# Projection stage of a state-space block: per-group scalars copied to a fixed place, and both halves of the heads' products after the first projection

## The chip, the cores and the metric

The kernel runs on one core of one Trainium2 chip. The metric is the time of one execution in microseconds (us), as the median of several runs. TensorE (PE) multiplies matrices, VectorE (DVE) and ScalarE (ACT) work on rows of up to 128 partitions, GpSimd (POOL) helps, SyncE (SP) issues most transfers.

## The reference

A layer with three parts, each added to `x` (64 sequences of 64 tokens, width 512): cross-attention over 128 context rows, a selective state-space block, and a small router with top-8 experts. The change lies in the second part, which is, cut to what matters:

```python
proj = jnp.einsum('bld,pd->blp', hidden_states, in_proj_w)     # gate | x, B, C | dt
conv = conv_bias                                               # depthwise, K = 4 taps in time
for k in range(K):
    conv = conv + pad[:, k:k + L, :] * conv_weight[:, k]
xBC = jax.nn.silu(conv)
...
state = state * dA_t[..., None, None] + dtx_t[..., None] * B_t[:, :, None, :]
y_t = jnp.einsum('bhpn,bhn->bhp', state, C_t)                  # scanned over the 64 tokens
...
y = y + x * D                                                  # skip factors, one for each head
yn = rmsnorm over 512 channels of a group, * norm_weight * silu(gate)
out = jnp.einsum('bli,di->bld', yn, out_proj_w)
```

There are 8 groups (G) of 8 heads. The kernel computes the scan over time as products: for each sequence, B and C give a 64 x 64 matrix, which is weighed by decays and multiplied with the values of each head.

## The kernel before

The program has four stages, one after the other: attention (A), input normalisation and the `dt` values (B), projection and heads (C, from about 0.53 ms to 3.23 ms of the span), and the router (D). The change lies in stage C and in the loading of constants at the start.

Stage C runs 8 groups (`g`) x 8 token tiles of 512 tokens. One tile of one group is a *turn*, `it = g * 8 + j * 2 + par`, written as loops over `g` and `j` with two turns in the body, `par` 0 and `par` 1. I call them even and odd turns. Groups 0 to 6 are a loop on VectorE and on SyncE; the last group is written after it, with the constant `G - 1` in place of the loop's register on VectorE.

Each engine works through its own list in the written order and waits on semaphores. For one turn:

- TensorE (`c_pe_turn`) does ten projections (`project`, L786, 12 matmuls of 512 columns each, into banks 0 to 2 in rotation; `ORDER` mixes six convolution inputs with four gates), the heads' products of the *preceding* turn in two halves (`heads_out`, L801, tiles of 64 x 64, into banks 4, 5 and 6, 7), the sum for a scale (L810), the product of B and C (`cb_product`, L845), four transposes (`turn_x`, L858), the norm's sums (`norm_sums`, L816) and four output products (`out_product`, L834).
- ScalarE (`c_act_turn`) takes a projection from its bank with bias and last tap (`tap`, L934), does `silu` (L939), the gates (L947), the square for the scale (`square_gated`, L911), `act_high` (L267), the square for the norm (`square`, L916), and the skip product (`skip`, L955).
- VectorE (`c_dve_turn`) adds the other three taps (`conv`, L1051, three instructions for each of six inputs), adds the heads' products to `y` (`y_add`, L990), multiplies with the gate (`y_gate`, L996), scans the decays (`scan`, L1064), and does `weigh`, `head_values` (L1057) and `add_out` (L1034).
- GpSimd (`c_pool_turn`) subtracts for the low halves of the next group's weights (`pool_low`, L272) and adds up the squares (L1113, L1115), on which `norm_sums` waits.

`turn_x(0)` waits for `silu(2)`, so for `conv(2)`. The scalars of taps, bias and skip lie in three tensors and are addressed with the group's register, as here for a tap: 

```python
i = g * CT + n
dve.scalar_tensor_tensor(out=o[:, :, s:], in0=h[:, :, 0:SEQ - s], scalar=cw[:, bass.ds(i, 1), tap],
                         in1=o[:, :, s:], op0=ALU.mult, op1=ALU.add).then_inc(c_conv.sem, 1)
```

Of the kernel before, what the change touches and what calls it, by code (L numbers as in the profile page):

```python
# [8 lines left out]
ALU = mybir.AluOpType  # L9
ACT = mybir.ActivationFunctionType  # L10
AX_X = mybir.AxisListType.X

P = 128
BATCH, SEQ, DM = 64, 64, 512
KT = DM // P
PAIRS = BATCH * SEQ // P
TILES = 8
# [4 lines left out]
H, HP, N_ST, G = 64, 64, 128, 8  # L22
HG = H // G
CT = 6
# [28 lines left out]
        return turn * self.per + (n + self.credit)  # L53


def build(nc, x, ctx_in, mask, w_all, w_dt, conv_w, conv_b, dt_bias, a_log, d_skip, norm_w,
          w_router, b_router, e_bias, ident_in, parity_in, eye_in, out, xt_d, da_d, w_d, wo_d):
    x_v = x.rearrange("(n b) s d -> n (b s) d", b=2)
    out_v = out.rearrange("(n b) s d -> (b s) n d", b=2)
# [2 lines left out]
    with ExitStack() as ctx:  # L62
        def sb(name, shape):
            return ctx.enter_context(nc.sbuf_tensor(name, shape, F32))
# [4 lines left out]
        def signal(name, per, credit=0):  # L69
            return Signal(sem(name), per, credit)  # L70
# [7 lines left out]
        eye = sb("eye", [P, TOK])  # L78
        half_neg = sb("half_neg", [P, 4])
        dt_tok = sb("dt_tok", [P, PAIRS, H])  # L80
        cw = sb("cw", [P, (G + 1) * CT, 4])
        cb = sb("cb", [P, G * CT])
        dsk = sb("dsk", [P, G * 4])
        nw = sb("nw", [P, (G + 2) * 4])
        small = sb("small", [P, 64])
        wo_unscale = sb("wo_unscale", [P, G + 1])
# [24 lines left out]
        consts_in = sem("consts_in")  # L111
        N_CONSTS = 16 * 4
        more_in = sem("more_in")
        N_MORE = 16 * 5
        half_set = sem("half_set")
        v_zero = sem("v_zero")
        ones_set = sem("ones_set")
# [69 lines left out]
        def one(v, n):  # L187
            return v[:, bass.ds(n, 1)]
# [58 lines left out]
        def pool_taps(pool, group):  # L247

            pool.wait_ge(w_sc.sem, w_sc.at(group, 4))
            pool.sem_inc(stand, 1)  # L250
            taps = cw[:, bass.ds(group * CT, CT), :]
            pool.tensor_tensor(taps, taps, one(w_unscale, group).unsqueeze(2).broadcast_to([P, CT, 4]), ALU.mult) \
                .then_inc(w_tap.sem, 1)

        def act_scale(act, u, t, group):
# [494 lines left out]
        c_norm = signal("c_norm", 1)  # L750
        c_o = signal("c_o", 4)
        c_tap = signal("c_tap", CT)
        c_silu = signal("c_silu", CT)
        c_gate = signal("c_gate", GATES, GATES)
        c_sq = signal("c_sq", 1)
# [34 lines left out]
        def heads_out(pe, it, half):  # L790
            pe.wait_ge(c_m.sem, c_m.at(it - 1, 2 * half + 2))
            if half == 0:
                pe.wait_ge(c_dtx.sem, c_dtx.at(it - 1, 4))
            else:
                pe.wait_ge(c_acc.sem, c_acc.at(it - 1, 4))
            pe.sem_inc(stand, 1)
            for q2 in range(2):
                q = 2 * half + q2
                for h in range(HG):
                    for b in range(2):  # L800
                        mm = pe.matmul(bank[4 + 2 * half + b][64 * (h % 2):64 * (h % 2) + 64,  # L801
                                                   (h // 2) * P + q2 * SEQ:(h // 2) * P + (q2 + 1) * SEQ],
                                       dtx[64 * b:64 * b + 64, q, h * HP:(h + 1) * HP],
                                       mm_sb[64 * b:64 * b + 64, q, h * SEQ:(h + 1) * SEQ], start=True, stop=True)
            mm.then_inc(c_y.sem, 1)
# [60 lines left out]

        def c_dve_group(dve, g):
            dve.wait_ge(w_tap.sem, w_tap.at(g, 1))
            dve_bound(dve, g + 1, bank[3][:, 256:256 + 2 * TILES])

        def c_act_group(act, g):
            act.wait_ge(w_tap.sem, w_tap.at(g, 1))

        def c_pe_turn(pe, g, j, par):
            it = g * TILES + j * 2 + par
            heads_out(pe, it, 0)
            pe.wait_ge(c_xt[par].sem, c_xt[par].at(g * 4 + j, 16))
            pe.wait_ge(c_wbc.sem, c_wbc.at(g, 16))
            project(pe, it, par, 0)
            heads_out(pe, it, 1)  # L880
            pe.wait_ge(c_wgate.sem, c_wgate.at(g, 16))
            project(pe, it, par, 1)
            project(pe, it, par, 2)
            project(pe, it, par, 3)
            pe.wait_ge(c_wxa.sem, c_wxa.at(g, 16))
            project(pe, it, par, 4)
            total_square(pe, it)
            cb_product(pe, it, g)
            project(pe, it, par, 5)
            project(pe, it, par, 6)  # L890
            turn_x(pe, it, 0)
            norm_sums(pe, it)
            project(pe, it, par, 7)
            pe.wait_ge(c_wxb.sem, c_wxb.at(g, 16))
            project(pe, it, par, 8)
            turn_x(pe, it, 1)
            if par == 1:
                pe.wait_ge(c_wo.sem, c_wo.at(g, 16))
            out_product(pe, it, 0)
            project(pe, it, par, 9)  # L900
            turn_x(pe, it, 2)
            out_product(pe, it, 1)
            out_product(pe, it, 2)
            turn_x(pe, it, 3)
            out_product(pe, it, 3)
# [19 lines left out]
        def c_act_turn(act, g, j, par):  # L925
            it = g * TILES + j * 2 + par

            def tap(n):
                i = g * CT + n
                act.wait_ge(c_proj.sem, c_proj.at(it, PLACE[n] + 1))  # L930
                if n >= 3:
                    act.wait_ge(c_silu.sem, c_silu.at(it, n - 2))
                act.sem_inc(stand, 1)
                act.activation(cv[:, n % 3, :], bank[PLACE[n] % 3][:, :], ACT.Identity, bias=cb[:, bass.ds(i, 1)],  # L934
                               scale=cw[:, bass.ds(i, 1), 3]).then_inc(c_tap.sem, 1)

            def silu(n):
                act.wait_ge(c_conv.sem, c_conv.at(it, 3 * n + 3))
                act.activation(bc[:, n, :] if n < 2 else xs[:, n - 2, :], cv[:, n % 3, :], ACT.Silu) \  # L939
                    .then_inc(c_silu.sem, 1)  # L940

            def gate(n):
                act.wait_ge(c_proj.sem, c_proj.at(it, PLACE[CT + n] + 1))
                if n == 0:
                    act.wait_ge(c_ylo.sem, c_ylo.at(it - 1, 2))
                act.sem_inc(stand, 1)
                act.activation(gs[par][:, n, :], bank[PLACE[CT + n] % 3][:, :], ACT.Silu,  # L947
                               scale=one(w_unscale, g)).then_inc(c_gate.sem, 1)

            def skip(t):  # L950
                act.wait_ge(c_silu.sem, c_silu.at(it, 3 + t))
                if t == 0:
                    act.wait_ge(c_ssum.sem, c_ssum.at(it, 2))
                act.sem_inc(stand, 1)
                act.activation(y[:, t, :], xs[:, t, :], ACT.Copy, scale=dsk[:, bass.ds(g * 4 + t, 1)]).then_inc(c_xd.sem, 1)  # L955

            tap(0)
            silu(0)
            gate(0)
            act_scale(act, it + TILES, j, g + 1)  # L960
            tap(1)
            square_gated(act, it, 1 - par)
            gate(1)
            act_high(act, it + TILES)
            silu(1)
            square(act, it)
            tap(2)
            silu(2)
            gate(2)
            tap(3)  # L970
            y_high(act, it, 1 - par)
            silu(3)
            gate(3)
            skip(0)
            tap(4)
            skip(1)
            silu(4)
            tap(5)
            skip(2)
            silu(5)  # L980
            skip(3)
            act_square(act, it + 2 * TILES, j * 2 + par, j, g + 2)
# [54 lines left out]
        def c_dve_turn(dve, g, j, par, tail=False):  # L1037
# [1 line left out]
            u = j * 2 + par  # L1039

            def conv(n):
                i = g * CT + n
                h = bank[PLACE[n] % 3][:, :].rearrange("p (b t) -> p b t", t=SEQ)
                o = cv[:, n % 3, :].rearrange("p (b t) -> p b t", t=SEQ)
                for tap in range(3):
                    s = 3 - tap
                    if tap == 0:
                        dve.wait_ge(c_tap.sem, c_tap.at(it, n + 1))
                    else:
                        dve.wait_ge(c_conv.sem, c_conv.at(it, 3 * n + tap))  # L1050
                    dve.scalar_tensor_tensor(out=o[:, :, s:], in0=h[:, :, 0:SEQ - s], scalar=cw[:, bass.ds(i, 1), tap],  # L1051
                                             in1=o[:, :, s:], op0=ALU.mult, op1=ALU.add).then_inc(c_conv.sem, 1)

            def head_values(t):
# [12 lines left out]
            def weigh(q):  # L1067
                if q == 0:
# [3 lines left out]
                dve.tensor_tensor(m, m, bank[3][:, q * SEQ:(q + 1) * SEQ].unsqueeze(1).broadcast_to([P, HG, SEQ]),  # L1072
                                  ALU.mult).then_inc(c_m.sem, 1)

            y_add(dve, it, 0)
            conv(0)
            y_add(dve, it, 1)
            y_gate(dve, it, 1 - par)
            scan(0)
# [343 lines left out]
        def _(sp):  # L1423
# [4 lines left out]
                sp.dma_start(dst, src).then_inc(consts_in, 16)  # L1428
            load_x(sp, 1)
            load_ctx(sp, 1, 1, first=True)  # L1430
            for dst, src in ((eye[:, :], eye_in), (cw[:, :, :], conv_w), (cb[:, :], conv_b), (dsk[:, :], d_skip),
                             (nw[:, :], norm_w)):
                sp.dma_start(dst, src).then_inc(more_in, 16)
            load_square(sp, 0, first=True)
            load_split(sp, 0, first=True)
# [445 lines left out]
```

## Time and profile before

| what | value |
|---|---|
| median of 3 runs | 3357.9 us (3356.06 to 3358.88) |
| the profiled execution's own time | 3354.55 us |
| its span, first to last instruction | 3352.8 us |
| PE busy over the span | 3202.8 us (96%) |
| DVE busy | 2744.2 us (82%) |
| ACT busy | 1928.7 us (58%) |
| POOL busy | 918.5 us (27%) |
| mean granted TensorE clock | 0.987 of 2.4 GHz |

Busy time adds up recorded instructions of an engine. Times of a row in the trace are counted from the first instruction of the span. A row of the timeline merges equal instructions that follow one another; the time in square brackets is how long the engine stood idle just before, and what ended that. Matmul ends are modelled, so the distance between two starts is the better measure of what TensorE needs.

### The profile page before, as it was taken

The numbers are of one execution on the slowest core, as the hardware profiler recorded it, in microseconds if no ns is written. First come the engines' busy times: TensorE is split into PE (matmuls) and PEld (weight loads), VectorE is DVE, ScalarE is ACT, GpSimd is POOL, SyncE is SP. The second block draws the span as 40 slices with busy tenths as digits, with TensorE's granted clock in tenths as the row PEclk, the third lists the DMA queues.
The fourth block names the chain that finished last, engine by engine and source line by source line (L and its number), as shares of the span: only waits on it lengthen the run. The fifth ranks groups of instructions, "written<-read, shape, count | busy, mean of one in ns | idle before, by whom it ended". The sixth has DMA issues, their size and how long they took to land. (4 is left out here: it accounts for less than half of the span.)

```text
span 3352.8 us, 79869 instructions
## 1 busy us (share of the span) xinstructions
PE 3202.8 (96%) x27988; PEld 1738.4 (52%) x27988; DVE 2744.2 (82%) x4063; ACT 1928.7 (58%) x2938; POOL 918.5 (27%) x683
## 2 busy tenths in 40 slices
PE   7878878999999999999999999999999999999997
PEld 5656644555555555555555555555555555555553
DVE  8998997888888888888888888888888888888877
ACT  7898885555555555555555555555555555555556
POOL 7788822111111111111111211121112111111114
PEclk9999989999999999999999999999999999999998
DMA  2222143223323232234222423342223323332202
GB/s 81 61 79 70 46 156 99 82 81 90 119 83 83 89 120 83 83 89 120 83 83 83 127 83 83 83 127 83 83 83 114 95 80 80 114 95 83 70 28 101
DMA packets 141143, 299.51 MB, mean 89 GB/s; under 512 B 15008, under 2 KB 60704, under 8 KB 131872
## 3 DMA queue, kind: packets, MB, share of 16 engines
q1 hardware_dynamic: 138912, 290.44, 29.5%
q0 software_dynamic: 2176, 8.39, 0.8%
q8 instruction: 28, 0.46, 0.1%
q14 instruction: 27, 0.22, 0.0%
HBM read 247.93 MB, written 50.86 MB: 89 GB/s over the span
## 5 line engine op out<-in xcount | busy, mean ns | idle before, releaser
L786 PE MATMUL bank<-work 128*128 128x512 f16 x7680 | 1712.7, 379 | 0.0
L786 PEld LDWEIGHTS bank<-work 128*128 128x128 f16 x7680 | 736.5, 98 | 860.0 <-issue 1.6
L1051 DVE SCALAR_TENSOR_TENSOR work<-bank,cw,work 128x488 f32<-128x488 f32 (+2 forms) x1152 | 840.9, 730 | 201.6 <-ACT work L934 136.4
L834 PE MATMUL bank<-work 128*128 128x512 f16 x3120 | 706.2, 379 | 0.0
L939 ACT ACTIVATE work<-work 128x512 f32<-128x512 f32 x384 | 241.5, 629 | 723.9 <-DVE work L1051 723.4
L272 POOL TENSOR_TENSOR work<-work 128x896 f16<-128x896 f32 x72 | 162.5, 2258 | 1757.4 <-ACT work L267 1757.4
L934 ACT ACTIVATE work<-bank,cb,cw 128x512 f32<-128x512 f32 x384 | 297.3, 774 | 559.5 <-PE bank L786 559.5
L834 PEld LDWEIGHTS bank<-work 128*128 128x128 f16 x3120 | 305.6, 98 | 326.0 <-issue 1.6
L1064 DVE TENSOR_TENSOR_SCAN work<-work,eye 128x512 f32<-128x512 f32 x256 | 410.1, 1623 | 0.0
L1034 DVE SCALAR_TENSOR_TENSOR acc<-bank,work,acc 128x512 f32 (+1 forms) x260 | 194.2, 747 | 208.6 <-PE bank L834 208.3
L405 POOL TENSOR_TENSOR work<-work,small 128x1024 f32<-128x1024 f32 x128 | 242.6, 1897 | 58.1 <-DVE small L394 57.8
L1057 DVE TENSOR_TENSOR work<-bank,dt_tok 128x512 f32<-128x512 f32 x256 | 174.3, 681 | 80.6 <-PE bank L858 80.6
L1113 POOL TENSOR_TENSOR work<-work 128x1024 f32<-128x1024 f32 x64 | 202.5, 3164 | 5.5 <-ACT work L916 1.9
L955 ACT ACTIVATE work<-work,dsk 128x512 f32<-128x512 f32 x256 | 182.5, 713 | 10.5 <-ACT work L939 6.6
L990 DVE TENSOR_TENSOR work<-work,bank 128x512 f32<-128x512 f32 x260 | 166.4, 682 | 17.6 <-PE bank L801 16.0
L378 DVE SCALAR_TENSOR_TENSOR work<-bank,work 128x512 f32<-128x512 f32 x256 | 164.0, 682 | 19.1 <-PE bank L366 18.3
L947 ACT ACTIVATE work<-bank,w_unscale 128x512 f32<-128x512 f32 x256 | 172.7, 675 | 2.4 <-PE bank L786 0.5
L424 PE MATMUL bank<-ident,work 128*128 128x128 f32 x1024 | 146.3, 288 | 22.1 <-ACT work L411 12.3
L1072 DVE TENSOR_TENSOR work<-work,bank 128x512 f32<-128x512 f32 x256 | 167.4, 679 | 0.0
L1018 DVE SCALAR_TENSOR_TENSOR work<-work 128x1024 f16<-128x1024 f32 x130 | 160.7, 1278 | 1.7 <-ACT work L923 1.7
L858 PE MATMUL bank<-ident,work 128*128 128x128 f32 x1024 | 156.6, 275 | 5.4 <-ACT work L939 5.4
L801 PEld LDWEIGHTS bank<-work 64*64 64x64 f32 x8320 | 134.1, 135 | 52.2 <-issue 51.9
(150 smaller groups left out, 3363.9 us busy)
## 6 DMA issues: line engine op xcount, KB each, us to landing
work<-in_w_all SPq DMA_DIRECT2D x154, 448.0 KB, 4.5
work<-xt SPq DMA_DIRECT2D x64, 1024.0 KB, 4.8
work<-da SPq DMA_DIRECT2D x128, 512.0 KB, 6.9
w_split<-work SPq DMA_DIRECT2D x72, 320.0 KB, 7.1
work<-w_split SPq DMA_DIRECT2D x24, 512.0 KB, 4.3
wo_split<-work SPq DMA_DIRECT2D x72, 128.0 KB, 7.4
acc<-in_x SPq DMA_DIRECT2D x32, 256.0 KB, 3.1
work<-w_split SPq DMA_DIRECT2D x8, 1024.0 KB, 5.9
```

The source lines that it names most:

```text
L405: pool.tensor_tensor(heads, heads, low_of(half, part).unsqueeze(2).broadcast_to([P, 8, T_CTX]), ALU.subtract) \
L786: mm = pe.matmul(b[:, :], w_g[:, w_part, n, k, :], xT[:, par, x_part, k, :], start=s == 0, stop=s == len(steps) - 1)
L834: mm = pe.matmul(bank[6 + q % 2][:, :], yn[:, y_part, t, q * P:(q + 1) * P], w_o[:, w_part, t, :], start=s == 0, stop=s == len(steps) - 1)
L934: act.activation(cv[:, n % 3, :], bank[PLACE[n] % 3][:, :], ACT.Identity, bias=cb[:, bass.ds(i, 1)], scale=cw[:, bass.ds(i, 1), 3]).then_i ...
L939: act.activation(bc[:, n, :] if n < 2 else xs[:, n - 2, :], cv[:, n % 3, :], ACT.Silu) \
L947: act.activation(gs[par][:, n, :], bank[PLACE[CT + n] % 3][:, :], ACT.Silu, scale=one(w_unscale, g)).then_inc(c_gate.sem, 1)
L955: act.activation(y[:, t, :], xs[:, t, :], ACT.Copy, scale=dsk[:, bass.ds(g * 4 + t, 1)]).then_inc(c_xd.sem, 1)
L1034: dve.scalar_tensor_tensor(out=a, in0=bank[6 + q % 2][:, :], scalar=rs[:, q:q + 1], in1=a, op0=ALU.mult, op1=ALU.add).then_inc(c_acc.sem, 1)
L1051: dve.scalar_tensor_tensor(out=o[:, :, s:], in0=h[:, :, 0:SEQ - s], scalar=cw[:, bass.ds(i, 1), tap], in1=o[:, :, s:], op0=ALU.mult, op1=A ...
L1057: dve.tensor_tensor(dtx[:, :, t * P:(t + 1) * P].rearrange("p q (h c) -> p q h c", c=HP), bank[4 + t % 2][:, :].rearrange("p (q h c) -> p ...
L1064: dve.tensor_tensor_scan(mm_sb[:, q, :], da[:, q, :], eye[:, :], 0.0, ALU.mult, ALU.add) \
L1113: pool.tensor_tensor(y[:, 0:2, :], y[:, 0:2, :], y[:, 2:4, :], ALU.add).then_inc(c_ssum.sem, 1)
```

## The change

Taps, biases and skip factors come from the host as one array, `[P, 9 groups, 34]`, with one DMA into `con` in place of three DMAs into `cw`, `cb` and `dsk`. `pool_taps` scales the taps in `con`. At the start of each group VectorE copies the 34 columns of that group to `now`, and all uses (`tap`, `conv`, `skip`) read `now` at an address that is constant in the program. ScalarE waits for that copy at the start of a group. In a turn, TensorE does the first projection, then both halves of `heads_out`, then the second projection; before, it did half 0, the first projection, half 1. VectorE does `conv(0)` ahead of `y_add(0)` and `y_add(1)`; before, it lay between the two.

```diff
+        con = sb("con", [P, G + 1, CT * 4 + CT + 4])
+        now = sb("now", [P, CT * 4 + CT + 4])
...
-        N_MORE = 16 * 5
+        N_MORE = 16 * 3
...
         def c_dve_group(dve, g):
             dve.wait_ge(w_tap.sem, w_tap.at(g, 1))
+            dve.sem_inc(stand, 1)
+            dve.wait_ge(c_xd.sem, c_xd.at(g * TILES - 1, 4))
+            dve.tensor_copy(now[:, :], con[:, bass.ds(g, 1), :].rearrange("p o n -> p (o n)")).then_inc(c_now.sem, 1)
+            dve.wait_ge(c_now.sem, c_now.at(g, 1))
+            dve.sem_inc(stand, 1)
             dve_bound(dve, g + 1, bank[3][:, 256:256 + 2 * TILES])

         def c_act_group(act, g):
-            act.wait_ge(w_tap.sem, w_tap.at(g, 1))
+            act.wait_ge(c_now.sem, c_now.at(g, 1))
+            act.sem_inc(stand, 1)

         def c_pe_turn(pe, g, j, par):
             it = g * TILES + j * 2 + par
-            heads_out(pe, it, 0)
             pe.wait_ge(c_xt[par].sem, c_xt[par].at(g * 4 + j, 16))
             pe.wait_ge(c_wbc.sem, c_wbc.at(g, 16))
             project(pe, it, par, 0)
+            heads_out(pe, it, 0)
             heads_out(pe, it, 1)
...
-                act.activation(cv[:, n % 3, :], bank[PLACE[n] % 3][:, :], ACT.Identity, bias=cb[:, bass.ds(i, 1)],
-                               scale=cw[:, bass.ds(i, 1), 3]).then_inc(c_tap.sem, 1)
+                act.activation(cv[:, n % 3, :], bank[PLACE[n] % 3][:, :], ACT.Identity, bias=now[:, CT * 4 + n:CT * 4 + n + 1],
+                               scale=now[:, 4 * n + 3:4 * n + 4]).then_inc(c_tap.sem, 1)
...
-                    dve.scalar_tensor_tensor(out=o[:, :, s:], in0=h[:, :, 0:SEQ - s], scalar=cw[:, bass.ds(i, 1), tap],
+                    dve.scalar_tensor_tensor(out=o[:, :, s:], in0=h[:, :, 0:SEQ - s], scalar=now[:, 4 * n + tap:4 * n + tap + 1],
...
+            conv(0)
             y_add(dve, it, 0)
-            conv(0)
             y_add(dve, it, 1)
             y_gate(dve, it, 1 - par)
```

What stands where is shown next as rows of the two programs: source line, instruction, result and sources, and its size. `ISA` and `REGISTER_ALU` rows are the sequencer's own work (registers and waits).

TensorE before, start of an even turn; L801 are the heads' products, L786 the projections:

```order
L793 REGISTER_ALU
L801 MATMUL bank<-work 64x64 x32
L877 ISA
L878 ISA
L782 ISA
L786 MATMUL bank<-work 128x512 x12
L795 REGISTER_ALU
L801 MATMUL bank<-work 64x64 x32
L786 MATMUL bank<-work 128x512 x24
```

TensorE of the change, same place (heads' products at L802, projections at L787):

```order
L884 ISA
L783 ISA
L787 MATMUL bank<-work 128x512 x12
L792 ISA
L794 REGISTER_ALU
L802 MATMUL bank<-work 64x64 x32
L796 REGISTER_ALU
L802 MATMUL bank<-work 64x64 x32
L787 MATMUL bank<-work 128x512 x24
```

The first projection has moved ahead, and the two halves stand next to each other.

VectorE before, start of an even turn; L990 is `y_add`, L1051 the taps of `conv`:

```order
L987 ISA
L990 TENSOR_TENSOR work<-work,bank 128x4x2x64 x2
L1048 ISA
L1051 ISA
L1051 SCALAR_TENSOR_TENSOR work<-bank,cw,work 128x8x61
L1050 ISA
L1051 ISA
L1051 SCALAR_TENSOR_TENSOR work<-bank,cw,work 128x8x62
L1050 REGISTER_ALU
L1051 ISA
L1051 SCALAR_TENSOR_TENSOR work<-bank,cw,work 128x8x63
L985 REGISTER_ALU
```

VectorE of the change, same place (`conv` at L1056, `y_add` at L996):

```order
L1056 SCALAR_TENSOR_TENSOR work<-bank,now,work 128x8x61
L1055 ISA
L1056 SCALAR_TENSOR_TENSOR work<-bank,now,work 128x8x62
L1055 REGISTER_ALU
L1056 SCALAR_TENSOR_TENSOR work<-bank,now,work 128x8x63
L991 ISA
L993 ISA
L996 TENSOR_TENSOR work<-work,bank 128x4x2x64 x2
L991 REGISTER_ALU
L996 TENSOR_TENSOR work<-work,bank 128x4x2x64 x2
```

The convolution stands first, and the row `L1051 ISA` ahead of each of its instructions is gone.

VectorE before, the first convolution of an odd turn:

```order
L1048 ISA
L1051 SCALAR_TENSOR_TENSOR work<-bank,cw,work 128x8x61
L1050 ISA
L1051 SCALAR_TENSOR_TENSOR work<-bank,cw,work 128x8x62
L1050 REGISTER_ALU
L1051 SCALAR_TENSOR_TENSOR work<-bank,cw,work 128x8x63
```

Here, before the change too, no row `L1051 ISA` stands ahead of the instructions; in the last group neither the even nor the odd turns have one.

## Rows read from the trace of the kernel before

**Rows 1.** Stretch, length, busy us of PE, PEld, DVE, ACT, POOL; clock, DMA.

```profile
600.00:3200.00 2600.00, 2594.54 (x20820) 1340.58 (x20819) 2103.23 (x2868) 1354.18 (x1961) 482.41 (x265) 1.00 0.31 91
```

**Rows 2.** Waits of TensorE in that stretch: total us, times, longest.

```profile
PE bank L858 <- ACT work L939: 5.4, 27, 0.2
```

**Rows 3.** TensorE timeline (start, us, engine, line), an odd turn, then an even one.

```profile
1578.00 1.16 PE L801 MATMUL bank<-work 64*64 64x64 f32 x64
1579.09 2.76 PE L786 MATMUL bank<-work 128*128 128x512 f16 x12
1581.78 1.16 PE L801 MATMUL bank<-work 64*64 64x64 f32 x64
1582.88 10.53 PE L786 MATMUL bank<-work 128*128 128x512 f16 x48
...
1599.26 0.60 PE L858 MATMUL bank<-ident,work 128*128 128x128 f32 x4
1599.70 0.95 PE L816 MATMUL bank<-work 128*128 128x1 f32 x8
...
1620.04 1.16 PE L801 MATMUL bank<-work 64*64 64x64 f32 x64
...
1641.74 0.65 PE L858 MATMUL bank<-ident,work 128*128 128x128 f32 x4 [0.18 <-ACT work L939]
...
1662.80 1.16 PE L801 MATMUL bank<-work 64*64 64x64 f32 x64
```

**Rows 4.** TensorE timeline, starts of an even and the next turn, last group.

```profile
2976.75 1.16 PE L801 MATMUL bank<-work 64*64 64x64 f32 x64
...
3018.80 1.16 PE L801 MATMUL bank<-work 64*64 64x64 f32 x64
```

**Rows 5.** Line L1051 in the even turn of rows 3: ns min/median/max.

```profile
L1051 DVEq FUSED_REGOPS  x18: 57/60/81, 1625.0 to 1657.1; - x18
```

**Rows 6.** VectorE timeline, the odd turn of rows 3.

```profile
1582.81 2.27 DVE L1051 SCALAR_TENSOR_TENSOR work<-bank,cw,work 128x488 f32<-128x488 f32 x3 [2.21 <-ACT work L934]
1584.99 1.28 DVE L990 TENSOR_TENSOR work<-work,bank 128x512 f32<-128x512 f32 x2
1586.31 2.29 DVE L996 TENSOR_TENSOR work<-work 128x2048 f32<-128x2048 f32 x1
```

**Rows 7.** VectorE timeline, the even turn of rows 3.

```profile
1628.84 2.29 DVE L996 TENSOR_TENSOR work<-work 128x2048 f32<-128x2048 f32 x1
```

**Rows 8.** ScalarE timeline, `silu(2)` of the odd turn.

```profile
1598.00 0.63 ACT L939 ACTIVATE work<-work 128x512 f32<-128x512 f32 x1 [2.54 <-DVE work L1051]
```

**Rows 9.** Timeline of the second and third scan, odd turn.

```profile
1591.82 1.21 DVE L1064 TENSOR_TENSOR_SCAN work<-work,eye 128x512 f32<-128x512 f32 x1
1592.94 2.85 DVE L1064 TENSOR_TENSOR_SCAN work<-work,eye 128x512 f32<-128x512 f32 x1
```

**Rows 10.** GpSimd timeline, odd turn, then one row of the even.

```profile
1592.66 2.06 POOL L272 TENSOR_TENSOR work<-work 128x896 f16<-128x896 f32 x1 [12.66 <-ACT work L267]
1594.87 3.08 POOL L1113 TENSOR_TENSOR work<-work 128x1024 f32<-128x1024 f32 x1
1598.03 1.29 POOL L1115 TENSOR_TENSOR work<-work 128x512 f32<-128x512 f32 x1
...
1634.85 2.63 POOL L272 TENSOR_TENSOR work<-work 128x896 f16<-128x896 f32 x1 [32.59 <-ACT work L267]
```

**Rows 11.** TensorE timeline up to 1539.82, half 1 of another turn.

```profile
1539.01 1.02 PE L801 MATMUL bank<-work 64*64 64x64 f32 x53
```

**Rows 12.** Timeline of the end of stage C, TensorE, then VectorE.

```profile
3229.05 2.20 PE L801 MATMUL bank<-work 64*64 64x64 f32 x128
...
3230.28 2.48 DVE L990 TENSOR_TENSOR work<-work,bank 128x512 f32<-128x512 f32 x4 [0.29 <-PE bank L801]
```

**Rows 13.** VectorE timeline, first turn of a group.

```profile
1538.43 1.28 DVE L990 TENSOR_TENSOR work<-work,bank 128x512 f32<-128x512 f32 x2 [0.22 <-issue]
1540.28 0.72 DVE L1051 SCALAR_TENSOR_TENSOR work<-bank,cw,work 128x488 f32<-128x488 f32 x1 [0.56 <-ACT work L934]
```

More of the change, by code:

```diff
@@ L53, in at, with build @@
         return turn * self.per + (n + self.credit)
-def build(nc, x, ctx_in, mask, w_all, w_dt, conv_w, conv_b, dt_bias, a_log, d_skip, norm_w,
+def build(nc, x, ctx_in, mask, w_all, w_dt, per_group, dt_bias, a_log, norm_w,
           w_router, b_router, e_bias, ident_in, parity_in, eye_in, out, xt_d, da_d, w_d, wo_d):
@@ L80, in build @@
         dt_tok = sb("dt_tok", [P, PAIRS, H])
-        cw = sb("cw", [P, (G + 1) * CT, 4])
-        cb = sb("cb", [P, G * CT])
-        dsk = sb("dsk", [P, G * 4])
+        con = sb("con", [P, G + 1, CT * 4 + CT + 4])
+        now = sb("now", [P, CT * 4 + CT + 4])
         nw = sb("nw", [P, (G + 2) * 4])
@@ L250, in pool_taps @@
             pool.sem_inc(stand, 1)
-            taps = cw[:, bass.ds(group * CT, CT), :]
-            pool.tensor_tensor(taps, taps, one(w_unscale, group).unsqueeze(2).broadcast_to([P, CT, 4]), ALU.mult) \
+            taps = con[:, bass.ds(group, 1), 0:CT * 4]
+            pool.tensor_tensor(taps, taps, one(w_unscale, group).unsqueeze(2).broadcast_to([P, 1, CT * 4]), ALU.mult) \
                 .then_inc(w_tap.sem, 1)
@@ L752, in build @@
         c_tap = signal("c_tap", CT)
+        c_now = signal("c_now", 1)
         c_silu = signal("c_silu", CT)
@@ L928, in tap @@
             def tap(n):
-                i = g * CT + n
                 act.wait_ge(c_proj.sem, c_proj.at(it, PLACE[n] + 1))
@@ L954, in skip @@
                 act.sem_inc(stand, 1)
-                act.activation(y[:, t, :], xs[:, t, :], ACT.Copy, scale=dsk[:, bass.ds(g * 4 + t, 1)]).then_inc(c_xd.sem, 1)
+                act.activation(y[:, t, :], xs[:, t, :], ACT.Copy, scale=now[:, CT * 5 + t:CT * 5 + t + 1]).then_inc(c_xd.sem, 1)
             tap(0)
@@ L1041, in conv @@
             def conv(n):
-                i = g * CT + n
                 h = bank[PLACE[n] % 3][:, :].rearrange("p (b t) -> p b t", t=SEQ)
@@ L1430, in _ @@
             load_ctx(sp, 1, 1, first=True)
-            for dst, src in ((eye[:, :], eye_in), (cw[:, :, :], conv_w), (cb[:, :], conv_b), (dsk[:, :], d_skip),
-                             (nw[:, :], norm_w)):
+            for dst, src in ((eye[:, :], eye_in), (con[:, :, :], per_group), (nw[:, :], norm_w)):
                 sp.dma_start(dst, src).then_inc(more_in, 16)
@@ L1857 @@
         "w_dt": k_major(w[-H:][None])[0],
-        "conv_w": np.pad(channel_tiles(a["L0_attn_conv_weight"]), ((0, 0), (0, CT), (0, 0))),
-        "conv_b": channel_tiles(a["L0_attn_conv_bias"][:, None])[:, :, 0],
+        "per_group": np.pad(np.concatenate([
+            channel_tiles(a["L0_attn_conv_weight"]).reshape(P, G, CT * 4),
+            channel_tiles(a["L0_attn_conv_bias"][:, None]).reshape(P, G, CT),
+            np.repeat(a["L0_attn_D"], HP).reshape(G, 4, P).transpose(2, 0, 1)], 2), ((0, 0), (0, 1), (0, 0))),
         "dt_bias": a["L0_attn_dt_bias"][:, None], "a_log": a["L0_attn_A_log"][:, None],
-        "d_skip": np.repeat(a["L0_attn_D"], HP).reshape(G * 4, P).T,
         "norm_w": np.pad(a["L0_attn_norm_weight"].reshape(G * 4, P).T, ((0, 0), (0, 8))),
```

## The prediction, made before the changed kernel ran

> **What bounds the kernel now.** I read the busy times first, then the waits, then TensorE's timeline turn by turn. In stage C TensorE is busy in 2594.54 of 2600 us at the full 2.4 GHz, VectorE in 2103 us [rows 1]. So only two things can shorten the stage: less for TensorE to do, or fewer gaps in it. The list of waits shows one regular gap: 27 times the transposes of `turn_x(0)` wait for ScalarE's `silu` [rows 2]. TensorE's timeline shows what that is worth. An odd turn runs from 1578.00 to 1620.04, 42.04 us; the even turn behind it to 1662.80, 42.76 us [rows 3]. The even turn has the wait. In the last group an even turn takes 3018.80 - 2976.75 = 42.05 us [rows 4]: there it has none. One wait with what follows it (weights not loaded ahead, the norm's sums late) thus costs 0.71 us, and 27 of them 27 x 0.71 = 19.2 us.
>
> What is late is VectorE. In an even turn each tap has a register instruction of 57 to 81 ns directly ahead of it, 18 in a turn [rows 5]; the two programs' rows show it as `L1051 ISA`, behind the wait, and an odd turn and the last group have none. `y_gate` starts 8.31 us behind the turn's first row in an odd turn (1586.31), 8.80 in an even one (1628.84) [rows 3, 6, 7], and `conv(2)`, `silu(2)` and the transposes stand behind it.
>
> From here on I count from the moment at which TensorE is free for a turn, 0.10 us ahead of its first L801 row: twelve matmuls need 12 x (10.53 - 2.76)/36 = 2.59 us, and 1579.09 + 2.59 = 1581.68, where L801 starts only at 1581.78 [rows 3]. So the odd turn's zero is 1577.90, and its parts are: `conv(0)` 4.91, `y_add(1)` 7.09, `y_gate` 8.41 [rows 6]; `silu(2)` 20.10 [rows 8]; transposes 21.36, norm's sums 21.80 [rows 3].
>
> **The change, part by part.**
>
> *Fixed addresses.* The register rows ahead of the taps are gone in even turns, so VectorE there runs as in an odd one, and the 27 waits go: -19.2 us. The last group of this same trace is the test of it. ScalarE and VectorE lose a few register instructions more, off TensorE's path, counted as nothing.
>
> *Heads' products together.* Before, a turn has two short runs of 64 x 64 products, each with projections or output products on both sides. Each costs 0.10 us to enter (above) and something to leave: 53 of its 64 instructions have started within 0.81 us [rows 11], about 0.0153 us each, so 64 take 0.98, but the next projection starts 1.10 behind (1582.88 - 1581.78) [rows 3]. That leaves 0.12. Joined, one entry and one exit go: 0.22 us. The stage's end has the joined form already: 128 in 2.20 us against 1.16 for 64 [rows 3, 12], so the second half adds 1.04 in place of 1.10, a saving of 0.06 beside the entry; there it may still have waited for the last `add_out`. Bounds: 0.16 and 0.22 a turn; I take 0.22, since behind a whole projection that `add_out` is long done. 64 x 0.22 = 14.1 us. If the entry were paid again between the halves, nothing would be left: that is the lower end.
>
> The Trainium skill ("TensorEngine Tiling (Array Packing)", Key Properties) says that a change of the tiling mode drains TensorE. Two of four such changes in a turn go. By that rule the join saves two drains a turn, and the trace's 0.10 and 0.12 us agree with there being one at each end.
>
> *VectorE's new order.* `y_add(0)` used to fill the wait for `conv(0)`; now it stands behind it, 1.3 us more on the path. In return the first projection needs no heads ahead of it: it ends at 2.59 in place of 3.78 (1581.68 - 1577.90). `conv(0)` started 1.13 behind that end (1582.81), so now at 3.72. Its taps take 2.18 (1584.99 - 1582.81) [rows 6], to 5.90. The four additions of both `y_add` take 2.48 and a wait of 0.04 when they stand together, as at the stage's end [rows 12]: `y_gate` at 8.42, against 8.41 in an odd turn and 8.90 in an even one. The heads' products are done by 4.8, so `y_add` doesn't wait. All behind it keeps its distance: `silu(2)` at 20.11, done 0.63 later [rows 8] and seen by TensorE, with an estimated 0.13 for the signal, at 20.87; TensorE is at `turn_x(0)` at 21.36 - 0.22 = 21.14. No wait, 0.27 us to spare.
>
> *GpSimd.* The norm's sums wait for L1115, which ended at 1598.03 + 1.29 = 1599.32, that is 21.42 [rows 10]; with the same 0.13 or so for the signal, 21.55, and 21.56 with the order above. TensorE gets there at 21.80 - 0.22 = 21.58. This is the tightest place: all but nothing to spare, and each further 0.1 us costs 6.4. I take off 1 us for turns in which it is late.
>
> GpSimd and VectorE also block each other. The third scan takes 2.85 us, the second 1.21 [rows 9]. L272 starts at 1592.66, inside the second scan, and ends at 1594.72, 1.69 behind that scan's end at 1593.03; the third scan ends 1.21 behind L272's end, within 0.15 us [rows 9, 10]. So they take turns: scan, L272, scan, L1113. The order holds as long as L272 is ready after the second scan's start. From `y_gate`'s start that scan is 5.51 us away (1591.82 - 1586.31) [rows 6, 9], L272 6.01 in an even turn (1634.85 - 1628.84) [rows 7, 10]. Both hang on `y_gate`, so the change keeps the order with 0.50 us to spare, and the third scan's loss stays as it is.
>
> *Start of a group.* The copy of 34 columns, with waits both ways, is some 0.35 us by the small operations there (idle 0.22 ahead of `y_add`) [rows 13]. Before, VectorE then did `y_add(0)` and idled 0.56 until `conv(0)` at 1540.28. Now it is ready at 1538.43 + 0.35 = 1538.78 and the tap arrives at 1540.28 - 1.19 = 1539.09. Hidden, with 0.3 us to spare; uncovered it would be 8 x 0.35 = 3 us. What queues behind the copy is the bound of the next group's weights, needed a turn later. ScalarE waits for the copy, but its first tap comes over 1 us later.
>
> *Constants at the start.* Two DMA issues fewer; VectorE's wait for them lies behind other work. Bounds 0 to 1 us less; I take 0.
>
> Sum against the profiled execution: 3354.55 - 19.2 - 14.1 + 1 = 3322.3 us; 33 rounded, off the runs' median, which is 3.35 above that execution: 3357.9 - 33 = 3325 us.
>
> **The rivals.**
>
> *A, the join is given back.* The heads' entry is paid between the halves, or GpSimd's sums and VectorE hold TensorE at its old pace. Every turn then takes the 42.05 us of an odd one: only the 19.2 stay, 3357.9 - 19.2 = 3338.7 us. For it: the 0.02 us to spare at the norm's sums. Against: the stage's end, where joined halves are shorter.
>
> *B, more than counted.* GpSimd's chain starts at ScalarE, whose square can start a little sooner now that its second tap comes 0.2 us sooner; nothing waits, and the start gains 1 us: 0.22 in full plus some 0.05 of small gaps a turn, 3357.9 - 19.2 - 14.1 - 3.2 - 1 = 3320, down to 3316.
>
> *C, slower: the order at the shared port turns over.* If the second scan comes more than 0.50 us later against L272, then L272 goes first (1.69), then the second scan (1.21), then L1113 takes the port (2.16, from the third scan's end at 1595.79 to its own at 1597.95), then the third scan (1.21) [rows 9, 10]: it ends 6.27 behind L272's start in place of 3.13 (1595.79 - 1592.66). 3.14 less the 0.27 to spare is 2.87 us a turn: 64 x 2.87 - 33 = 151 more, 3509 us. The mere doubling of `y_add(0)` (1.3 us) isn't enough for it, since both sides follow `y_gate`. The Trainium skill ("SBUF — State Buffer", SBUF: two separate sides) has the rule: the pair of ports is an exclusive lock, and whoever starts first keeps it for the whole instruction. The rows agree (2.85 against 1.21 us).
>
> *D, the addresses don't matter,* and the even turns wait on for another reason: -14.1 less what the wait swallows, 3344 to 3358. Against it stands the last group.
>
> **How the numbers follow.** Forecast 0.45 (3321 to 3332), A 0.26, B 0.14, C 0.04, D 0.06, and 0.05 for a small loss elsewhere. The range 3315 to 3343 takes in forecast, A and B with 0.85 and leaves a little of each for their edges. A measurement of this kernel can tell about 0.2%, 6.7 us. All of forecast, A and B and half of D are faster by more: 0.90; same 0.05; slower 0.05.
>
> **What the profile after would show.** Even and odd turns of equal length, near 41.83 us. No L1051 register rows; no regular wait at `turn_x(0)`. One L801 row of 128 in a turn, about 2.15 us. `y_gate` 8.4 us behind the turn's start. Third scan still 2.85 us. Wrong would be: a regular wait of TensorE at the norm's sums or at the transposes, turns of 42.05, or a second scan that is the long one.

## The result and the profile after

| | before | changed |
|---|---|---|
| median | 3356.98 us (3355.52 to 3358.88) | 3326.16 us (3321.82 to 3327.79) |
| profiled execution, its own time | 3354.55 us | 3321.82 us |
| its span | 3352.8 us | 3320.0 us |
| TensorE clock over the span | 0.987 | 0.99 |

The ratio is 0.9909, with a 95% interval of 0.9896 to 0.9921. The forecast was 3325 us, the chance of faster 0.90. In the medians the change brings 30.8 us, in the profiled executions 32.7.

The long stretch of stage C, same columns as [rows 1], of the changed kernel:

```profile
600.00:3170.00 2570.00, 2570.00 (x20819) 1343.69 (x20818) 2097.82 (x2875) 1358.76 (x1962) 487.10 (x265) 1.00 0.32 92
```

TensorE is recorded as busy without a break. Its list of waits for this stretch is empty; the 27 waits of [rows 2] are gone. What is left is on its weight loads (PEld, the loading of a matrix into the array ahead of the product that uses it), whose list of waits reads (total us, times, longest):

```profile
PEld bank L802 <- issue: 26.3, 62, 0.4
PEld bank L859 <- issue: 1.0, 6, 0.2
PEld bank L817 <- DVE work L1018: 0.8, 5, 0.2
```

The timeline of TensorE in one turn, to be held against [rows 3]:

```profile
1606.59 2.75 PE L787 MATMUL bank<-work 128*128 128x512 f16 x12
1609.27 2.10 PE L802 MATMUL bank<-work 64*64 64x64 f32 x128
1611.31 10.53 PE L787 MATMUL bank<-work 128*128 128x512 f16 x48
...
1627.69 0.60 PE L859 MATMUL bank<-ident,work 128*128 128x128 f32 x4
1628.13 1.03 PE L817 MATMUL bank<-work 128*128 128x1 f32 x8
1629.02 5.34 PE L787 MATMUL bank<-work 128*128 128x512 f16 x24
...
1651.14 2.10 PE L802 MATMUL bank<-work 64*64 64x64 f32 x128
```

From 1609.27 to 1651.14 are 41.87 us; the turn before it, which is of the other parity, takes 41.86. The first projection starts at 1606.59, which is the turn's zero. It ends at 1609.18; the heads' products enter 0.09 us later and take 2.04 us until the next projection. Before, two runs took 2 x (0.10 + 1.10) = 2.40 us; now it is 2.13. The sums for the norm start at 1628.13 and the next projection 0.89 us behind them; in an odd turn before it was 0.81.

VectorE in the same turn, against [rows 6, 7, 9]:

```profile
1610.28 2.27 DVE L1056 SCALAR_TENSOR_TENSOR work<-bank,now,work 128x488 f32<-128x488 f32 x3 [2.55 <-ACT work L940]
1612.47 2.47 DVE L996 TENSOR_TENSOR work<-work,bank 128x512 f32<-128x512 f32 x4
1614.97 2.29 DVE L1002 TENSOR_TENSOR work<-work 128x2048 f32<-128x2048 f32 x1
...
1620.48 3.98 DVE L1069 TENSOR_TENSOR_SCAN work<-work,eye 128x512 f32<-128x512 f32 x2
```

`y_gate` (L1002) starts 8.38 us behind the turn's zero. The second and third scan still need 3.98 us together. GpSimd, against [rows 10]:

```profile
1621.09 2.29 POOL L272 TENSOR_TENSOR work<-work 128x896 f16<-128x896 f32 x1 [32.05 <-ACT work L267]
1623.34 3.27 POOL L1118 TENSOR_TENSOR work<-work 128x1024 f32<-128x1024 f32 x1
1626.69 1.29 POOL L1120 TENSOR_TENSOR work<-work 128x512 f32<-128x512 f32 x1
```

L272 comes 0.61 us behind the second scan's start at 1620.48. L1120 ends at 1627.98, 0.15 us ahead of TensorE's sums: nothing to spare, as forecast. L1118 and L1120 are its two additions, L1113 and L1115 before.

### The profile page after: what moved, and what is told of

Its sections match the earlier page's. It is cut to its first block and busy times, and to the rows that moved or that the text cites. A ratio compares the mean times of both kernels' runs of the same rounds, so it can differ in the third digit from the quotient of the medians.

```text
span 3320.0 us, 79088 instructions
## 1 busy us (share of the span) xinstructions
PE 3173.9 (96%) x27988; PEld 1737.2 (52%) x27988; DVE 2738.3 (82%) x4071; ACT 1933.1 (58%) x2938; POOL 924.5 (28%) x683
## 5 line engine op out<-in xcount | busy, mean ns | idle before, releaser
L787 PE MATMUL bank<-work 128*128 128x512 f16 x7680 | 1712.6, 379 | 0.0
L787 PEld LDWEIGHTS bank<-work 128*128 128x128 f16 x7680 | 741.8, 99 | 869.3 <-issue 2.2
L1056 DVE SCALAR_TENSOR_TENSOR work<-bank,now,work 128x488 f32<-128x488 f32 (+2 forms) x1152 | 840.4, 729 | 174.5 <-ACT work L940 146.8
L272 POOL TENSOR_TENSOR work<-work 128x896 f16<-128x896 f32 x72 | 162.4, 2255 | 1729.1 <-ACT work L267 1729.1
L940 ACT ACTIVATE work<-bank,now 128x512 f32<-128x512 f32 x384 | 297.9, 776 | 492.7 <-PE bank L787 492.2
L1118 POOL TENSOR_TENSOR work<-work 128x1024 f32<-128x1024 f32 x64 | 209.2, 3268 | 0.3 <-ACT work L923 0.3
L961 ACT ACTIVATE work<-work,now 128x512 f32<-128x512 f32 x256 | 182.5, 713 | 7.6
L378 DVE SCALAR_TENSOR_TENSOR work<-bank,work 128x512 f32<-128x512 f32 x256 | 163.9, 681 | 18.6 <-PE bank L366 17.8
L424 PE MATMUL bank<-ident,work 128*128 128x128 f32 x1024 | 146.5, 288 | 21.3 <-ACT work L411 11.7
L1024 DVE SCALAR_TENSOR_TENSOR work<-work 128x1024 f16<-128x1024 f32 x130 | 160.6, 1277 | 1.7 <-ACT work L930 1.7
L996 DVE TENSOR_TENSOR work<-work,bank 128x512 f32<-128x512 f32 x260 | 160.5, 678 | 0.3 <-PE bank L802 0.3
L394 DVE TENSOR_REDUCE small<-work 128x8 f32<-128x1024 f32 x128 | 156.2, 1220 | 4.4
L859 PEld LDWEIGHTS bank<-ident,work 128*128 128x128 f32 x1024 | 128.0, 141 | 49.5 <-issue 1.0
```

Source lines behind the costliest of these rows:

```text
L787: mm = pe.matmul(b[:, :], w_g[:, w_part, n, k, :], xT[:, par, x_part, k, :], start=s == 0, stop=s == len(steps) - 1)
L961: act.activation(y[:, t, :], xs[:, t, :], ACT.Copy, scale=now[:, CT * 5 + t:CT * 5 + t + 1]).then_inc(c_xd.sem, 1)
L1118: pool.tensor_tensor(y[:, 0:2, :], y[:, 0:2, :], y[:, 2:4, :], ALU.add).then_inc(c_ssum.sem, 1)
```

## The experiments

All times are medians. Each ratio is against runs of the kernel before on the same chip, whose medians were 3356.07 us (for each part alone, VectorE's order and the first run on GpSimd's order), 3355.79 (whose register instructions, `pool_low` last and the changed kernel again), 3356.13 (the two short delays and the join on TensorE) and 3354.53 (the chained delay).

### Each part alone

Fixed addresses alone: the changed kernel with both engines' old order.

```diff
+            heads_out(pe, it, 0)
             pe.wait_ge(c_xt[par].sem, c_xt[par].at(g * 4 + j, 16))
...
             project(pe, it, par, 0)
-            heads_out(pe, it, 0)
             heads_out(pe, it, 1)
...
+            y_add(dve, it, 0)
             conv(0)
-            y_add(dve, it, 0)
             y_add(dve, it, 1)
```

> The change's fixed addresses alone: copy to a fixed place, TensorE's and VectorE's order as before. My theory: the 27 or so waits of TensorE at turn_x(0) in even turns come from the register instruction ahead of each tap on VectorE. They go; even and odd turns both take 42.05 us and the time falls by about 19 us, to 3338 us (ratio 0.994). The rival, that the waits come from the place of the heads' products: even turns still take 42.76 us and the time stays within 3 us of before.

Measured: 3337.48 us, ratio 0.9947 (0.9934 to 0.9961), 18.6 us faster. TensorE's starts, both halves of two successive turns:

```profile
1610.84 1.16 PE L802 MATMUL bank<-work 64*64 64x64 f32 x64
1614.63 1.16 PE L802 MATMUL bank<-work 64*64 64x64 f32 x64
1652.89 1.16 PE L802 MATMUL bank<-work 64*64 64x64 f32 x64
```

42.05 us a turn, and no wait of TensorE in the stretch. The rival is out.

The new order alone, on the kernel before: the two moves above the other way round, with `cw`, `cb` and `dsk` as they were.

> The change's order alone (first projection, then both halves of the heads; conv(0) ahead of both y_add), with taps addressed by register as before. My theory: the two parts do not add up. In an even turn VectorE reaches y_gate at 2.59 + 0.42 + 0.94 + 2.43 + 2.52 = 8.90 us, as before, so TensorE still stands at turn_x(0) and an even turn keeps its 42.76 us; only the odd turns and the last group fall to 41.87. That is 36 x 0.18 = 6.5 us, to about 3350.5 us. The rival, that the parts add: the join takes 0.19 us off every turn, 12 us, to 3345 us.

Measured: 3349.65 us, ratio 0.9981 (0.9972 to 0.999), 6.4 us faster. Turns of 42.76, 41.88 and 42.74 us follow each other. So the parts do not add: 18.6 + 6.4 = 25.0 us, and together they bring 30.8. TensorE's waits show how the even turns lose:

```profile
PE bank L845 <- ACT work L939: 6.4, 27, 0.3
PE bank L858 <- ACT work L939: 5.4, 27, 0.2
```

The gap at the transposes stays, and a second one appears ahead of it, at the product of B and C, where TensorE now arrives sooner than `silu(1)`. What TensorE saves in an even turn it waits away.

### Whose register instructions

Fixed addresses on VectorE only, then on ScalarE only, both in the old order. For the first, ScalarE reads `con` with the group's register, in `tap` (shown) and in `skip`; for the second, VectorE does, in `conv`.

```diff
-                act.activation(..., bias=now[:, CT * 4 + n:CT * 4 + n + 1],
-                               scale=now[:, 4 * n + 3:4 * n + 4])
+                act.activation(..., bias=con[:, bass.ds(g, 1), CT * 4 + n],
+                               scale=con[:, bass.ds(g, 1), 4 * n + 3])
...
```

> Old order on all engines; VectorE's taps read the fixed place, ScalarE's taps, biases and skips are addressed by register. My theory: of the register instructions only those ahead of VectorE's taps matter; ScalarE's delay conv(0) of an even turn by 0.23 us, which leaves silu(2) 0.2 us ahead of TensorE. Even turns take 42.05 us, the time is 3338 us, as with both fixed. The rival, that ScalarE's register instructions matter: some 28 x 0.3 = 8 us are lost, 3346 us.

> Old order; ScalarE reads the fixed place, VectorE's taps are addressed by register. My theory: nine taps of VectorE stand ahead of silu(2), 0.08 us each, so silu(2) comes 0.7 us later than in an odd turn and TensorE waits some 0.2 us at turn_x(0); with what follows an even turn takes 42.3 to 42.6 us, and the time is 3345 to 3352 us. The rival (ScalarE's register instructions are the cause): 3338 us.

Measured: VectorE only 3338.04 us, ratio 0.995 (0.9936 to 0.9964), no wait of TensorE, which is all that both together bring. ScalarE only 3348.42 us, ratio 0.9982 (0.9973 to 0.9991). At `turn_x(0)` the weight loads wait for ScalarE 27 times, 11.7 us in all, against 11.8 before; of TensorE itself 6 waits are left of the 27. Its even turns take 42.50 us, the first of a group 42.72 to 42.74. The latter are 0.14 above what I expected, the time is within it. The first row and `silu(2)` of an even turn, then `silu(2)` of the even turn of [rows 3] in the kernel before, whose first row is at 1620.04:

```profile
1618.06 1.16 PE L802 MATMUL bank<-work 64*64 64x64 f32 x64
...
1638.73 0.63 ACT L945 ACTIVATE work<-work 128x512 f32<-128x512 f32 x1 [3.19 <-DVE work L1056]
```

```profile
1640.98 0.63 ACT L939 ACTIVATE work<-work 128x512 f32<-128x512 f32 x1 [3.19 <-DVE work L1051]
```

They are 20.67 us apart here and 20.94 before, against 20.00 in an odd turn of either. So the nine taps ahead of `silu(2)` put it back by 0.07 us each, and ScalarE's register instructions by 0.27 more. The cause of the wait is the instruction ahead of VectorE's taps; ScalarE's ones add a part, 7.4 us of the time, only while VectorE's are there.

### VectorE's order

> The changed kernel, but VectorE does y_add(0) ahead of conv(0) again. My theory: y_add(0) then waits for the first half of the heads (about 3.9 us behind the turn's zero), conv(0) starts at 5.2 in place of 3.7 and y_gate at about 8.7 in place of 8.4; TensorE waits for that at the norm's sums, about 0.3 us a turn: 41.87 + 0.3 = 42.17 us, some 19 us slower than the changed kernel, 3345 us. The rival, that VectorE's order has nothing to do with it because TensorE bounds the turn: 41.87 us, 3326 us.

Its edit is the VectorE move alone:

```diff
+            y_add(dve, it, 0)
             conv(0)
-            y_add(dve, it, 0)
             y_add(dve, it, 1)
```

Measured: 3346.24 us, ratio 0.997 (0.996 to 0.9981), turns of 42.17 to 42.23 us, the last of a group 42.32. VectorE's timeline shows it standing idle for the heads where it could have done `conv(0)`:

```profile
1620.42 1.28 DVE L996 TENSOR_TENSOR work<-work,bank 128x512 f32<-128x512 f32 x2 [2.89 <-PE bank L802]
1621.62 2.27 DVE L1056 SCALAR_TENSOR_TENSOR work<-bank,now,work 128x488 f32<-128x488 f32 x3
```

TensorE's sums for the norm then start 19.17 us behind its heads' products in place of 18.86 (1628.13 - 1609.27). Without the move on VectorE the join costs 9 us against fixed addresses alone, though TensorE itself has less to do.

### Delays of known size

To see how tight the path over VectorE is, I put memsets of free bank columns between the first scan and `conv(1)` of the changed kernel: one of 240 columns, twelve of 20.

```diff
             scan(0)
+            for at in range(272, 512, 20):
+                dve.memset(bank[3][:, at:at + 20], 0.0)
             conv(1)
```

> The changed kernel with one more VectorE operation in each turn, a memset of 240 columns of a bank that nobody reads, between the first scan and conv(1); about 0.3 us. Nothing of the result changes. My theory: the second scan still starts ahead of L272 (0.50 us to spare, 0.2 left), so the order at the shared port stays and the delay goes into the norm's sums as it is: turns of about 42.2 us, 3326 + 64 x 0.3 = 3345 us. The rival, that VectorE has room to spare because TensorE bounds the turn: 3326 us.

> The same with twelve memsets of 20 columns each, together about 1.0 us, more than the 0.50 us to spare. My theory: L272 now goes ahead of the second scan, L1118 ahead of the third, and conv(2) comes some 3 us later, not 1: turns of 44.5 to 45.2 us, some 3500 to 3540 us. The rival, a delay that is only added up: turns of 42.9 us, 3390 us.

Measured: 3343.0 us, ratio 0.996 (0.9945 to 0.9976), and 3347.8 us, ratio 0.9975 (0.9965 to 0.9984). The dose of the second was wrong: the twelve memsets overlap. From `y_gate` to the second scan are 5.51 us in the changed kernel, 5.75 and 5.86 in these two. So the delays are 0.24 and 0.35 us, and the turns, 42.11 and 42.22 us, are longer than 41.87 by just those amounts. What waits is TensorE at the norm's sums: they start 19.08 and 19.19 us behind the heads' products, 0.22 and 0.33 later than in the changed kernel. The second one's rows:

```profile
1621.40 2.10 PE L802 MATMUL bank<-work 64*64 64x64 f32 x128
...
1640.59 1.05 PE L817 MATMUL bank<-work 128*128 128x1 f32 x8
```

```profile
1627.10 2.29 DVE L1002 TENSOR_TENSOR work<-work 128x2048 f32<-128x2048 f32 x1
...
1632.96 3.98 DVE L1069 TENSOR_TENSOR_SCAN work<-work,eye 128x512 f32<-128x512 f32 x2
1633.21 2.65 POOL L272 TENSOR_TENSOR work<-work 128x896 f16<-128x896 f32 x1 [32.03 <-ACT work L267]
```

L272 comes 0.25 us behind the second scan: the order has not turned. A path with nothing to spare is shown, rival C is not tested. For that, four memsets, each waiting for the one before:

```diff
+        c_idle = signal("c_idle", 4)
...
             scan(0)
+            for k in range(4):
+                dve.memset(bank[3][:, 272:512], 0.0).then_inc(c_idle.sem, 1)
+                dve.wait_ge(c_idle.sem, c_idle.at(it, k + 1))
+                dve.sem_inc(stand, 1)
             conv(1)
```

> The two delays before were 0.24 and 0.35 us by their traces (small memsets overlap), both below the 0.50 us at which the order at the shared port should turn, and each came back one for one in the turn. Here four memsets of 240 columns stand between the first scan and conv(1), each waiting for the one before, together about 1 us. Nothing of the result changes. My theory: L272 goes ahead of the second scan and L1120 ahead of the third; conv(2) comes about 2.7 us later than in the changed kernel: turns near 44.6 us, some 3500 us. The rival, one for one: turns of about 42.9 us, 3390 us.

Measured: 3428.7 us, ratio 1.0225 (1.0208 to 1.0242), turns of 43.40 to 43.60 us. Neither. Its VectorE and GpSimd rows (the inserted lines shift the numbers: L1003 is `y_gate`, L1057 `conv`, L1123 GpSimd's first addition):

```profile
1615.03 2.29 DVE L1003 TENSOR_TENSOR work<-work 128x2048 f32<-128x2048 f32 x1
...
1620.47 2.27 DVE L1057 SCALAR_TENSOR_TENSOR work<-bank,now,work 128x488 f32<-128x488 f32 x3 [0.22 <-DVE bank L1087]
1622.66 2.56 DVE L1070 TENSOR_TENSOR_SCAN work<-work,eye 128x512 f32<-128x512 f32 x2
```

```profile
1621.15 1.88 POOL L272 TENSOR_TENSOR work<-work 128x896 f16<-128x896 f32 x1 [12.40 <-ACT work L267]
1625.28 2.35 POOL L1123 TENSOR_TENSOR work<-work 128x1024 f32<-128x1024 f32 x1 [2.26 <-ACT work L924]
```

The second scan is 7.63 us behind `y_gate` in place of 5.51, a delay of 2.12 us (twice what I had aimed at); added up one for one that would be turns of 43.99 us. The order did turn, L272 runs first. But it starts beside `conv(1)`, and neither takes longer for it (1.88 us and 2.27), and is over by 1623.03; the two scans behind it take 2.56 us, not 3.98. And L1123 doesn't come between them, because ScalarE's square (L924) is late as well. So the turned order gives 1.4 us back. What costs here is another wait, of TensorE:

```profile
1623.55 0.69 PE L847 MATMUL bank<-work 128*64 128x64 f32 x16 [1.54 <-ACT work L946]
```

The product of B and C waits for `silu(1)`, behind the delayed `conv(1)`. It starts 14.22 us behind the heads' products (L803 at 1609.33) in place of 12.61, 1.61 later. The norm's sums no longer lose their 0.08, and this turn is 1.53 us longer than 41.87.

### GpSimd's order

> The changed kernel, but GpSimd does pool_low (L272) behind the two additions for the norm's sums and not ahead of them. My theory: in the changed kernel TensorE's sums start within 0.15 us of the end of GpSimd's second addition in every turn and lose about 0.08 us; with L272 out of the way the additions end over 1 us sooner, the third scan takes 1.2 us in place of 2.85, and a turn takes 41.87 - 0.08 = 41.79 us, 5 us less, 3321 us. The rival: L272 then blocks the fourth scan, something later on VectorE is late instead, and the turn is no shorter than 41.87.

```diff
         def c_pool_turn(pool, it):
-            pool_low(pool, it + TILES)
             pool.wait_ge(c_sq.sem, c_sq.at(it, 1))
...
             pool.tensor_tensor(sq, y[:, 0, :], y[:, 1, :], ALU.add).then_inc(c_ssum.sem, 1)
+            pool_low(pool, it + TILES)
             pool.wait_ge(c_rms.sem, c_rms.at(it, 1))
```

Measured: 3341.26 us, ratio 0.9958 (0.9945 to 0.9972), turns of 42.14 to 42.18 us, the last of a group 42.30: the rival was right. The timeline of the end of its turn, all engines:

```profile
1627.54 2.33 DVE L1069 TENSOR_TENSOR_SCAN work<-work,eye 128x512 f32<-128x512 f32 x2
...
1630.99 2.27 DVE L1056 SCALAR_TENSOR_TENSOR work<-bank,now,work 128x488 f32<-128x488 f32 x3 [1.12 <-ACT work L940]
...
1634.03 1.89 POOL L272 TENSOR_TENSOR work<-work 128x896 f16<-128x896 f32 x1
...
1634.57 2.43 DVE L1069 TENSOR_TENSOR_SCAN work<-work,eye 128x512 f32<-128x512 f32 x1
```

The two scans need 2.33 us now, but of the 1.65 gained VectorE waits 1.12 for ScalarE's third tap, and the fourth scan takes 2.43 us in place of 1.21, beside L272. `conv(4)` is late and `turn_x(2)` waits for `silu(4)` behind it: 61 times in the list of waits, 39.1 us on the weight loads.

So `pool_low` goes last in the turn, where only `y_low` is beside it:

```diff
             pool.tensor_tensor(rr, ms, half_neg[:, :], ALU.pow).then_inc(c_r.sem, 1)
+            pool_low(pool, it + TILES)
```

> The changed kernel, but GpSimd does pool_low (L272) as its last work of a turn, behind the power for the norm. The run before (pool_low right behind the sums' additions) took the 0.08 us at the norm's sums away but blocked the fourth scan and made turn_x(2) wait. My theory: here L272 meets only y_low, 0.7 us, and VectorE still reaches conv(4) within the 0.49 us that turn_x(2) has to spare; a turn takes 41.87 - 0.08 = 41.79 us and the kernel 3321 us, 5 us less than the changed one. The rival: VectorE's conv(4) is late again and a turn takes 41.9 to 42.2 us.

Measured: 3318.42 us (3318.02 to 3323.07), ratio 0.9897 (0.9881 to 0.9912). The changed kernel, beside it on the same chip:

> The changed kernel as it is, for a comparison on the same chip. Both theories: 3326 us, turns of 41.87 us.

3323.57 us (3322.45 to 3327.78), ratio 0.991 (0.9895 to 0.9926), turns of 41.87 us. The version with `pool_low` last is 5.2 us ahead in the medians; the ratios' intervals overlap, but the traces agree with it in each turn: 64 x 0.08 = 5.1 us. Its rows:

```profile
1605.58 2.10 PE L802 MATMUL bank<-work 64*64 64x64 f32 x128
...
1647.37 2.10 PE L802 MATMUL bank<-work 64*64 64x64 f32 x128
```

```profile
1624.44 0.95 PE L817 MATMUL bank<-work 128*128 128x1 f32 x8
1625.25 5.34 PE L787 MATMUL bank<-work 128*128 128x512 f16 x24
...
1626.75 1.89 POOL L272 TENSOR_TENSOR work<-work 128x896 f16<-128x896 f32 x1
1627.77 3.14 DVE L1024 SCALAR_TENSOR_TENSOR work<-work 128x1024 f16<-128x1024 f32 x2
```

41.79 us a turn, the sums back at 0.81 us, `y_low` (L1024) 0.67 us longer, which nobody waits for. This kernel beats both.

### What the join is worth on TensorE

In the kernel with `pool_low` last VectorE and GpSimd have time to spare: TensorE waits for neither, with the halves together or apart. So the two orders differ by TensorE's own work alone. The edit is that of the first experiment, on the kernel with `pool_low` last.

> The kernel with pool_low last, but TensorE's and VectorE's order of before: the two halves of the heads' products apart, at the two sides of the first projection. There VectorE and GpSimd have time to spare, so the difference is what the join is worth on TensorE alone. My theory: an entry of 0.10 and an exit of 0.12 to 0.17 more in each turn, 42.05 us against 41.79, so 3318 + 64 x 0.26 = 3335 us. The rival (the join brought VectorE's order and nothing on TensorE): 41.8 us, 3318 us.

Measured: 3334.9 us, ratio 0.9939 (0.9925 to 0.9953), turns of 42.05 us. The join is worth 42.05 - 41.79 = 0.26 us a turn, 16.6 us over 64 turns, as the rows of the changed kernel say within 0.01 (2.40 against 2.13 us). The medians differ by 16.5 us, though they are of two chips.

## Where the prediction held and where not, step by step

- **The bound and the 27 waits.** Right. Fixed addresses alone gave 18.6 us against 19.2, and VectorE's taps alone give all of it. The last group of the trace before had been a sound test, and rival D, that the addresses don't matter, is out.
- **The join.** Forecast 0.22 us a turn, bounds 0.16 and 0.22. Measured 0.26, above the upper bound. Mis-sized was the exit: I had reckoned 0.12 us from how fast the products start; the two halves in one run take 2.04 us in place of 2.20, so it is 0.16. The four changes of tiling that I counted in a turn are not all: the product of B and C, in tiles of 128 x 64, makes two more, which stay. The row of the stage's end, which gave 0.06, was no measure of it: the same 128 products take 2.20 us there in the changed kernel too, against 2.10 in its turns. That those 0.10 us are the wait for the last `add_out` is likely, and not shown.
- **VectorE's order.** `y_gate` forecast at 8.42, measured 8.38; transposes 21.14, measured 21.10; sums 21.58, measured 21.54. The order on VectorE turned out to be necessary (9 us lost without it, against fixed addresses alone).
- **GpSimd, the tightest place.** Right in kind, too small in size. I took off 1 us; the sums take 0.89 in place of 0.81 us in nearly every turn, 64 x 0.08 = 5 us, which the version with `pool_low` last gets back. So rival A was there in part: of the 0.26 us it swallowed 0.08. The two errors nearly cancel, by luck: 0.26 - 0.08 = 0.18 us a turn, against 0.20 in the sum. Rival B, 0.05 us a turn beyond the full 0.22, did not come either: that would have been turns of 41.78 us.
- **Start of a group.** Forecast hidden, with 0.3 us to spare. Wrong, and small: the copy with its waits takes 0.64 us, not 0.35, from its start to the next operation's; the 0.23 us of idle time ahead of it stood ahead of the same operation before the change. The rows of the changed kernel:

```profile
1523.99 0.18 DVE L872 COPY now<-con 128x34 f32 x1 [0.23 <-issue]
1524.63 0.17 DVE L230 TENSOR_REDUCE work<-bank 128x2 f32<-128x16 f32 x1 [0.46 <-DVE now L872]
...
1526.54 2.27 DVE L1056 SCALAR_TENSOR_TENSOR work<-bank,now,work 128x488 f32<-128x488 f32 x3
```

  `conv(0)` starts 0.91 us behind its tap's start (1525.63) and has no wait for ScalarE; in the turn above it is 0.81. Six first turns, of the second to the seventh group, take 41.96 to 41.98 us, 0.10 us longer, 0.6 us in all. In the last group, where VectorE has a constant in place of the register, the first turn takes 41.86.
- **The sum.** As it stands it has a slip: 19.2 + 14.1 - 1 is 32.3 us and was rounded to 33, so by its own terms the forecast was 3325.6 us. From the second turn to the end of stage C the trace before has 2669.1 us, the one after 2639.1: 30.0 us. By the parts it is 19.2 + 63 x 0.18 - 0.6 = 29.9. The other 2.8 us between the two spans lie outside, 0.6 ahead of that and 2.2 behind. These parts differ by as much without it: the stretch behind stage C takes 123.75 us before and 121.59 after, but 124.77 with `pool_low` last, and the second turn starts at 559.20 in this trace of the changed kernel and at 560.52 in its other one.
- **Rival C.** It didn't come; L272 had 0.61 us to spare. With the order turned by a delay of 2.12 us its price, 2.87 us a turn, was not paid either: the scans got shorter, and the loss came from the product of B and C. I had let L272 push the scan by its whole length, though there most of it runs beside `conv(1)`, and had kept the square on time, though it hangs on the same `conv(1)`. What a delay just above 0.61 us costs, with L272 hardly beside `conv(1)`, stays open: the doses were 0.24, 0.35 and 2.12 us.

## What to carry to other kernels

When a loop body is written out twice and its two halves differ in length, compare the instruction rows of the two: the difference here was one register instruction behind each wait, 57 to 81 ns long, and the nine of 18 that stand ahead of `silu(2)` account for its delay. A saving on the bounding engine is only kept if what it waits for arrives sooner as well; here the order of the other engine, and the removal of its register instructions, had to come with it. Before delaying or moving an operation on an engine that shares a port, look at which neighbour it will then lie beside, not only at its rank.

## What the runs showed of the hardware

- A GpSimd operation and a VectorE scan with two inputs from SBUF do not run side by side. The second and third scan together take 3.98 us with L272 between them, 2.33 without, and 2.56 when L272 starts ahead of both. `y_low`, beside L272, goes from 2.47 to 3.14 us. The Trainium skill ("SBUF — State Buffer", SBUF: two separate sides) says that such a pair takes turns for whole instructions, and these rows agree.
- Entering and leaving a run of 64 x 64 products between 128 x 128 ones costs TensorE 0.26 us here, about 0.10 on the way in and 0.16 on the way out.
- Twelve memsets of 20 columns in a row on VectorE delay what follows by 0.35 us together, hardly more than one of 240 columns (0.24). Four of 240 columns, each waiting for the one before, delay it by 2.12 us, 0.53 each.
- A register instruction behind a wait, ahead of the waiting operation, takes 57 to 81 ns on VectorE and is not hidden: nine of them put `silu(2)` back by 0.67 us where ScalarE has none.
